# Casts of q's and k's parts moved from ScalarE to GpSimd, with two buffers, in an attention and mixture-of-experts kernel

**Profiler page.** How to read it: one execution, slowest core, us unless ns; L and a number is a source line. 1 busy time by engine, 2 the same in 40 slices (tenths; PEclk the granted TensorE clock), 3 DMA queues, 4 the chain that set the end, 5 groups by cost and what they waited for, 6 DMA issues and landing times. The chain is left out here.

```text
span 1134.0 us, 25932 instructions
## 1 busy us (share of the span) xinstructions
PE 949.8 (84%) x9149; PEld 734.8 (65%) x9149; DVE 826.1 (73%) x1735; ACT 762.5 (67%) x1932; POOL 722.9 (64%) x451
## 2 busy tenths in 40 slices
PE   3578998888898989889898989898986588879995
PEld 1456766666676766667666767666664466558884
DVE  5767888778787867776786878787876677636663
ACT  4467887778688868777786888787874356524442
POOL 3458667667776676585677767756740286746664
PEclk9689999999899989998998999999998599879998
DMA  6785555666565555556665655566660344212220
GB/s 231 154 161 131 114 112 121 149 140 142 126 142 118 113 131 116 126 125 139 130 145 116 149 115 114 131 129 139 142 152 19 139 148 123 79 44 61 70 62 13
DMA packets 71694, 136.38 MB, mean 120 GB/s; under 512 B 13168, under 2 KB 32502, under 8 KB 71312
## 3 DMA queue, kind: packets, MB, share of 16 engines
q1 hardware_dynamic: 68048, 128.39, 50.3%
q0 software_dynamic: 3520, 6.32, 1.9%
HBM read 20.85 MB, written 11.70 MB: 29 GB/s over the span
## 5 line engine op out<-in xcount | busy, mean ns | idle before, releaser
L653 DVE TENSOR_REDUCE negmax<-ps_s 128x1 f32<-128x128 f32 (+3 forms) x512 | 236.9, 483 | 146.6 <-PE ps_s L909 144.8
L906 PE MATMUL ps_s<-stack 128*128 128x128 f32 (+3 forms) x1024 | 265.8, 362 | 67.8 <-DMA stack<-halves 56.8
L484 ACT ACTIVATE probs<-ps_s,negmax 128x128 f32<-128x128 f32 (+3 forms) x512 | 270.0, 533 | 63.8 <-DVE negmax L653 62.5
L659 DVE TENSOR_TENSOR pt_lo<-ps_pt,pt_hi 128x384 f16<-128x384 f32 (+1 forms) x384 | 228.6, 595 | 42.0 <-ACT pt_hi L492 42.0
L918 PE MATMUL ps_pt<-ident,probs 128*128 128x128 f32 x1280 | 222.5, 289 | 25.2 <-ACT probs L484 24.0
L492 ACT CAST pt_hi<-ps_pt 128x384 f16<-128x384 f32 (+1 forms) x384 | 198.9, 518 | 2.3 <-PE ps_pt L918 1.9
L906 PEld LDWEIGHTS ps_s<-stack 128*128 128x128 f32 x1024 | 149.9, 198 | 76.7 <-DMA stack<-halves 65.5
L370 POOL TENSOR_TENSOR prod<-k_half,rope 128x1024 f32<-128x1024 f32 x64 | 151.6, 2387 | 70.7 <-ACT k_half L463 70.6
L932 PEld LDWEIGHTS ps_o<-v_parts,pt_hi 128*128 128x128 f16 x2560 | 147.8, 99 | 75.0 <-DVE pt_lo L659 26.4
L932 PE MATMUL ps_o<-v_parts,pt_hi 128*128 128x64 f16 x2560 | 166.5, 194 | 13.4 <-DVE pt_lo L659 13.1
L385 POOL TENSOR_TENSOR rot<-prod 128x1024 f32<-128x1024 f32 x62 | 147.0, 2387 | 20.9 <-DVE prod L612 16.1
(11 more groups left out here) (185 smaller groups left out, 1992.6 us busy)
## 6 DMA issues: line engine op xcount, KB each, us to landing
stack<-halves SPq DMA_DIRECT2D x512, 192.0 KB, 3.9
w_raw<-w_experts_dram SPq DMA_DIRECT2D x8, 768.0 KB, 4.9
routed<-zero_row SPq DMA_DIRECT2D x1, 2515.5 KB, 20.0
rows<-routed SPq DMA_DIRECT2D x39, 64.5 KB
xn<-xn_t SPq DMA_DIRECT2D x9, 256.0 KB, 4.3
xt_all<-xt SPq DMA_DIRECT2D x9, 256.0 KB, 4.0
rope<-rope_dram SPq DMA_DIRECT2D x1, 2048.0 KB, 9.6
xt_raw<-xt_all SPq DMA_DIRECT2D x8, 256.0 KB, 4.5
```

What stands on the lines that cost most here:

```text
L484: last = nc.scalar.activation(probs[u][:, cols], ps_s[:, j % 2, cols], ACT.Exp, bias=negmax[:, par, i, h:h + 1], accum_out=rowsum[:, par, ...
L653: last = nc.vector.tensor_reduce(negmax[:, par, i, h:h + 1], ps_s[:, j % 2, cols], AX_X, ALU.max, negate=True)
L659: nc.vector.tensor_tensor(pt_lo[u][:, :, :].rearrange("p k q -> p (k q)"), ps_pt[:, j % 2, 0:len(UNITS[u]) * P], pt_hi[u][:, :, :].rearran ...
L906: nc.tensor.matmul(ps_s[:, j % 2, cols], st[:, part, q0:q0 + P], st[:, 0, 0:w], start=(cols.start == 0 and part == 1), stop=False, skip_gr ...
```

**Old kernel.**

| | before |
|---|---|
| time, median of 3 runs | 1139.05 us (1132.92 to 1139.93) |
| profiled execution: time / span | 1135.83 us / 1134.0 us |
| TensorE busy | 949.8 us (84%) |
| VectorE busy | 826.1 us (73%) |
| ScalarE busy | 762.5 us (67%) |
| GpSimd busy | 722.9 us (64%) |
| granted TensorE clock, mean | 0.94 |

**Computes.**

```python
x = x + attention(layernorm(x), Wq, bq, Wkv, bkv, Wo, bo)   # 16 heads of 64, causal, rotary q and k
x = x + ffn(layernorm(x), ...)                              # shared GEGLU + one of 8 experts per token

# in attention, per head:
q, k = rope(q), rope(k)          # [t1*cos - t2*sin, t1*sin + t2*cos]
scores = where(causal, q @ k.T / sqrt(64), -inf)
out = softmax(scores) @ v
return out @ Wo + bo
```

**Modification.** The casts of the rotated q and k into `halves` go from ScalarE to GpSimd, and `halves` has two buffers, used in turn by the groups. The product of q's first half, which ScalarE biased into `qa_half` and GpSimd multiplied, is made by VectorE straight out of PSUM, as that of the second half was. The order of GpSimd's work in a group becomes: rotate, cast and low part of q, then normalisations, then products, rotation, cast and low part of k of the next group. The steps of the chunks move; the transposed input `xt` gets two buffers, and its transpose comes one group earlier. The raw weights share memory with the second buffer of `halves`.

```diff
-SLOT_OF = {QB: 0, OT0: 1, OT1: 2, LG: 3, BACK: 3, V01: 4, V23: 5, LNT: 6, WO: 7, QA: 8, KA: 9, KB: 10, LN2: 11}
+SLOT_OF = {QB: 0, OT0: 1, OT1: 2, BACK: 3, LNT: 7, QA: 4, KA: 5, KB: 6, WO: 8, V01: 9, V23: 10, LN2: 11, LG: 11}
...
-    qa_half = sb("qa_half", [P, SEQ], F32)
-    halves = sb("halves", [P, 2, 4, SEQ], F32R)
+    halves = [sb(f"halves{i}", [P, 2, 4, SEQ], F32R) for i in range(2)]
+    w_raw = halves[1][:, :, :, :].rearrange("p a k s -> p (a k s)").bitcast(F32)[:, 0:NG * (4 * P + GW)]
...
 # GpSimd
-            def q_first(G):
-
-                pool.wait_ge(qad, G - 1)
-                pool.wait_ge(radd, 2 * G)
-                nc.gpsimd.tensor_tensor(prod[:, 1, 0, :, :], qa_half[:, :].unsqueeze(1).broadcast_to([P, 2, SEQ]),
-                                        rope[:, 1, 0, :, :], ALU.mult).then_inc(qam, 1)
...
+            def high(G, kq):
+
+                pool.wait_ge(radd, 2 * G + kq + 1)
+                if G == 1:
+                    pool.wait_ge(wsplit, len(w_pieces))
+                if G > 1:
+                    for h in range(GROUP):
+                        pool.wait_ge(stacked[h], 64 * (G - 1))
+                nc.gpsimd.tensor_copy(halves[G % 2][:, :, kq, :], rot[:, kq, :, :]).then_inc(rhi, 1)
...
             def group_work(G, norm=None, norm2=None, next_k=True):
 
                 rotate(G, 1)
-                k_low(G)
+                high(G, 1)
+                q_low(G)
                 if norm is not None:
                     norm_rows(norm)
-                q_low(G)
                 if norm2 is not None:
                     norm2_rows(norm2)
                 if next_k:
-                    q_first(G + 1)
                     k_products(G + 1)
                     rotate(G + 1, 0)
+                    high(G + 1, 0)
+                    k_low(G + 1)
...
 # ScalarE
-                            if t == 2:
-                                high(G, 0, False)
-                            if t == 4:
-                                high(G, 1, False)
-                        if t == SLOT_OF[QA] and not (last and hg >= NG - 2):
-                            q_bias(G + 1, (hg + 2) % NG, chunk_at(b, hg, QA))
...
 # VectorE
                         if t == SLOT_OF[QB] and not tail:
-                            q_products(g + 1, 1, (hg + 1) % NG, chunk_at(b, hg, QB), False)
+                            q_products(g + 1, 1, (hg + 1) % NG, chunk_at(b, hg, QB, last), False)
+                        if t == SLOT_OF[QA] and not (last and hg >= NG - 2):
+                            q_products(g + 2, 0, (hg + 2) % NG, chunk_at(b, hg, QA, last), False)
```

More of the change, by code:

```diff
@@ L58, in chunks_of @@
     kinds += [] if last and hg >= GROUPS - 2 else [KA, KB, QA]
-    kinds += {1: [BACK, LN2], 2: [LG] if last else [LG, LNT]}.get(hg, [])
+    kinds += {1: [BACK, LN2] if last else [BACK, LN2, LNT], 2: [LG]}.get(hg, [])
     return sorted(kinds, key=lambda k: (SLOT_OF[k], -k))
@@ L96, in attention @@
     NG = GROUPS
-    w_raw = sb("aw_raw", [P, NG * (4 * P + GW)], F32)
     wqk_hi = sb("wqk_hi", [P, NG, 4, P], F16)
@@ L131, in attention @@
     wg_s = sb("wg_s", [P, EXPERTS], F32)
-    xt_hi = sb("xt_hi", [P, SEQ], F16)
-    xt_lo = sb("xt_lo", [P, SEQ], F16)
+    xt_hi = sb("xt_hi", [P, 2, SEQ], F16)
+    xt_lo = sb("xt_lo", [P, 2, SEQ], F16)
     k_half = sb("k_half", [P, 2, SEQ], F32)
-    qa_half = sb("qa_half", [P, SEQ], F32)
     prod = sb("prod", [P, 2, 2, 2, SEQ], F32)
     rot = sb("rot", [P, 2, 2, SEQ], F32)
-    halves = sb("halves", [P, 2, 4, SEQ], F32R)
+    halves = [sb(f"halves{i}", [P, 2, 4, SEQ], F32R) for i in range(2)]
     stack = [sb(f"stack{h}", [P, 3, SEQ], F32R) for h in range(GROUP)]
     v_parts = sb("v_parts", [P, 2, 2, QT, GW], F16)
+    w_raw = halves[1][:, :, :, :].rearrange("p a k s -> p (a k s)").bitcast(F32)[:, 0:NG * (4 * P + GW)]
     w_sum = sb("w_sum", [P, 2], F32)
@@ L204, in attention @@
         qmul = sem("qmul")
-        qad = sem("qad")
-        qam = sem("qam")
         radd = sem("radd")
@@ L278, in stack_head @@
                 for ab in range(2):
-                    src = halves[HALF * h:HALF * (h + 1), ab, :, :].bitcast(F32)
+                    src = halves[G % 2][HALF * h:HALF * (h + 1), ab, :, :].bitcast(F32)
                     dst = stack[h][HALF * ab:HALF * (ab + 1), :, :].bitcast(F32)
@@ L329, in _ @@
             pool.wait_ge(const, 5)
-            pool.sem_inc(qam, 1)
             def rstd_of(b):
@@ L371, in k_products @@
                                             rope[:, 0, ab, :, :], ALU.mult).then_inc(kmul, 1)
-            def q_first(G):
-                pool.wait_ge(qad, G - 1)
-                pool.wait_ge(radd, 2 * G)
-                nc.gpsimd.tensor_tensor(prod[:, 1, 0, :, :], qa_half[:, :].unsqueeze(1).broadcast_to([P, 2, SEQ]),
-                                        rope[:, 1, 0, :, :], ALU.mult).then_inc(qam, 1)
             def rotate(G, kq):
-                if kq:
-                    pool.wait_ge(qam, G)
-                pool.wait_ge(qmul if kq else kmul, G + 3 if kq else 2 * G + 2)
+                pool.wait_ge(qmul if kq else kmul, 2 * G + 2)
                 pool.wait_ge(rlo, 2 * (G - 1) + kq + 1)
@@ L386, in rotate @@
                                         ALU.add).then_inc(radd, 1)
+            def high(G, kq):
[6 more added lines that the diff above has]
+                nc.gpsimd.tensor_copy(halves[G % 2][:, :, kq, :], rot[:, kq, :, :]).then_inc(rhi, 1)
             def k_low(G):
                 pool.wait_ge(rhi, 2 * G + 1)
-                nc.gpsimd.tensor_tensor(halves[:, :, 3, :], rot[:, 0, :, :], halves[:, :, 0, :].bitcast(F32),
+                nc.gpsimd.tensor_tensor(halves[G % 2][:, :, 3, :], rot[:, 0, :, :], halves[G % 2][:, :, 0, :].bitcast(F32),
                                         ALU.subtract).then_inc(rlo, 1)
@@ L394, in q_low @@
                 pool.wait_ge(rhi, 2 * G + 2)
-                nc.gpsimd.tensor_tensor(halves[:, :, 2, :], rot[:, 1, :, :], halves[:, :, 1, :].bitcast(F32),
+                nc.gpsimd.tensor_tensor(halves[G % 2][:, :, 2, :], rot[:, 1, :, :], halves[G % 2][:, :, 1, :].bitcast(F32),
                                         ALU.subtract).then_inc(rlo, 1)
@@ L414, in batch @@
                     if not (last and hg == NG - 1):
-                        group_work(NG * b + hg + 1, b + 1 if hg == 1 and not last else None,
+                        group_work(NG * b + hg + 1, b + 1 if hg == 0 and not last else None,
                                    b if hg == 1 else None, not (last and hg == NG - 2))
@@ L422, in _ @@
             rotate(1, 0)
+            high(1, 0)
+            k_low(1)
             for b in range(BATCH):
@@ L431, in _ @@
             squares = rot[:, :, :, :].rearrange("p k h s -> p (k h s)").bitcast(BF16)
-            nc.scalar.activation(squares[:, 0:NG * (4 * P + GW)], w_raw[:, :], ACT.Square, accum_out=w_sum[:, 0:1]).then_inc(wsum, 1)
+            nc.scalar.activation(squares[:, 0:NG * (4 * P + GW)], w_raw, ACT.Square, accum_out=w_sum[:, 0:1]).then_inc(wsum, 1)
             def w_high(k):
@@ L441, in xt_high @@
                 act.wait_ge(chunk, m + 1)
-                nc.scalar.copy(xt_hi[:, :], ps_m[:, bank, :]).then_inc(xt_h, 1)
+                nc.scalar.copy(xt_hi[:, b % 2, :], ps_m[:, bank, :]).then_inc(xt_h, 1)
             def xt2_copy(b, at):
@@ L448, in xt2_copy, with high @@
                 nc.scalar.copy(xt2[:, :], ps_m[:, bank, :]).then_inc(xt2d, 1)
-            def high(G, kq, first):
+            def high(G, kq):
                 act.wait_ge(radd, 2 * G + kq + 1)
[L453 to L456, removed]
+                nc.scalar.copy(halves[G % 2][:, :, kq, :], rot[:, kq, :, :]).then_inc(rhi, 1)
             def k_bias(G, ab, hg, at, first):
@@ L463, in k_bias @@
                 nc.scalar.activation(k_half[:, ab, :], ps_m[:, bank, :], ACT.Identity, bias=bqk_s[:, hg, ab:ab + 1]).then_inc(kbd, 1)
[L465 to L469, removed]
             def v_first(G, c, par, at, first):
@@ L516, in batch @@
                                 if t == SLOT_OF[(V01, V23)[c]]:
-                                    v_first(G, c, (hg + 1) % 2, chunk_at(b, hg, (V01, V23)[c]), False)
-                            if t == 2:
-                                high(G, 0, False)
-                            if t == 4:
-                                high(G, 1, False)
-                        if t == SLOT_OF[QA] and not (last and hg >= NG - 2):
-                            q_bias(G + 1, (hg + 2) % NG, chunk_at(b, hg, QA))
+                                    v_first(G, c, (hg + 1) % 2, chunk_at(b, hg, (V01, V23)[c], last), False)
                         for kind in (KA, KB):
                             if t == SLOT_OF[kind] and not (last and hg >= NG - 2):
-                                k_bias(G + 1, kind, (hg + 2) % NG, chunk_at(b, hg, kind), False)
+                                k_bias(G + 1, kind, (hg + 2) % NG, chunk_at(b, hg, kind, last), False)
```

(45 more changed lines are left out.)

**Outcome.** The kernel now needs 7.7% less time.

The kernel after took 1047.9 us (median of 4 runs, 1043.48 to 1052.4), against 1135.99 us before in the same comparison: a ratio of 0.9226, 95% interval 0.9157 to 0.9295. The profiled execution took 1043.57 us with a span of 1041.8 us.

A forecast was written before the change was run, and what follows sets the result against it. Attention's lockstep was held up by late copies of q and k: 50 us gained there, 15 on ScalarE, 20 lost on VectorE, 45 net, plus a little from late normalisation groups, 1139 to about 1090 us, range 1063 to 1116.

The forecast's parts named there:

- The main cause: Attention groups: TensorE's 56.8 us in 32 waits for late q and k copies mostly goes; copies start at least 2.2 us earlier.
- the price of that wait: TensorE in attention: of 56.8 us of waits for the stack of q and k, 50 us gained.
- ScalarE, forecast at 15 us gained: ScalarE in attention: two casts of 1.04 us and one bias fewer per group, 0.5 us a group, 15 us gained.
- VectorE, forecast at 20 us lost: VectorE in attention: one added product of 1.27 us a group, about half hidden, 30 times 0.65, 20 us lost.
- the discount: VectorE and TensorE, both near 90% busy with shorter groups: a part of the gain taken as lost, no separate size.
- The strongest way to the other side: GpSimd's eight serial operations keep copies late, VectorE's 1.27 us lands in full, 38 us: 1177 us; over 1% slower: 0.05.

**Why the prediction was wrong: right in its cause, half in its size.**

The prediction said faster, because the copies of q and k into the stack, the operands of the scores, would no longer be late, and named 1090 us (1063 to 1116). The kernel took 1047.9 us: 88 us gained where 45 were forecast.

**The main cause** is the one it named. In the kernel before, TensorE waited 56.8 us for those copies, because ScalarE cast q and k only in fixed steps of its program. In one group of the kernel before, from the start of q's rotation to the first copy took 9.35 us; after the change it took 5.96. The prediction blamed the cast of q and left out the low part of k, 2.37 us on GpSimd, which waited for the cast of k and stood ahead of the low part of q; moving it to the group before is the largest piece of what was saved. With nothing changed in the kernel before but that the copies start early, from a tile that stands ready, it took 1046.45 us: 89 us less than before, the whole measured gain. With the kernel after unchanged but for copies that start 3.85 us later in each group, it took 1167.53 us, more than the 1135.99 of the kernel before.

**The step that failed is the price of that wait.** The prediction took the sum of the waits, 56.8 us, as the ceiling of what early copies can bring, and counted 50. They brought 89. The lateness alone accounts for that: with early copies and nothing else, TensorE lost not only the 56.8 us of waits but 28.6 us of busy time and 11.5 us of waits for exponentials, and attention ended 95.6 us earlier in the profiled execution. The accounts of the spans before and after the whole change show the same parts: of the 92.2 us between them, 53.4 are the wait for the copies, 31.7 are busy time of TensorE in the same 9149 matmuls, 23.9 are transposes that waited for exponentials, and 16.4 are lost again on new waits of the matmuls with V for the low part of the probabilities, which VectorE makes (53.4 + 31.7 + 23.9 - 16.4 = 92.6).

- The 31.7 us belong in large part to the clock. In the kernel before, a wait of 2.0 to 3.9 us had a stretch at 1.2 GHz at its end or right behind it, nine times between 100 and 722 us, some 41 us in all (seven were waits for the copies, two for exponentials); work at half speed loses at most half of that, about 20 us. The remaining 11 us were not taken apart; the ends of matmuls are modelled in such a trace. The Trainium skill, "TensorE: Matmul & The Clock Gate", section "HAM oscillation — how this bites in real kernels", tells of the same pattern: a wait for a DMA between bursts of matmuls throttles TensorE, and the next burst starts at half clock. The trace agrees: 0.60 and then 0.50 behind 3.27 us of waiting for a copy, and 1.00 from 74 to 774 us once the waits were gone. How much of the time the clock alone gives back was read from the rows; no run here changed it by itself.
- The 23.9 us are in part the same lateness, met a second time: late copies kept the single buffer busy that the casts write and the copies read, ScalarE's cast waited for it (11.1 us in 19 places in the kernel before), and the next exponential came late (in one place the cast waited 1.74 us and TensorE 2.33 us behind it). With early copies alone, and all of ScalarE's work in place, that wait of the casts was gone and TensorE's wait for exponentials fell from 24.0 to 12.5 us. With two casts per group put back on ScalarE as dead work, in the kernel after, it rose from 0.1 to 14.9 us: the other half is ScalarE's load itself.

**ScalarE, forecast at 15 us gained, was worth 8 to 13.** Two casts per group put back on ScalarE as dead work, in the kernel after, brought it to 1056.16 us, 8 us more; attention alone ended 12.9 us later in the profiled execution. The bias that also left ScalarE was not in that run, so 15 is not refuted.

**VectorE, forecast at 20 us lost, cost about 11.** With q's first product, 1.27 us on VectorE in each group, cut to a sixty-fourth of its columns, the kernel after took 1036.9 us, 11 us less; attention alone ended 9 us earlier. The forecast hid half of each product; about two thirds were hidden.

**No need for the discount shows.** The prediction held back part of the gain because TensorE and VectorE would both come near 90% busy. They came to 96% and 92% of attention, and the gain was there all the same. By the medians the measured terms add up to 86 us (89 and 8 gained, 11 lost), against 88; by the length of attention in one execution each, they add up to 99.5 (95.6 and 12.9 gained, 9.0 lost), against 91.9. So a loss of some 7 us where the terms overlap is not excluded, and the close sum of the medians is in part luck.

**The strongest way to the other side did not happen.** GpSimd's eight operations of a group were to end too late. The cast, taken at 2.37 us at most, took 1.04 us, and GpSimd waited 100.6 us in 31 places for VectorE's product of q before it rotated it: its work on k was done ahead every time. Nor did VectorE's product land in full: 38 us by that forecast, 11 measured. The Trainium skill, "GPSIMD Engine Reference", section "4.1 Engine selection", puts elementwise work with two inputs at about half of VectorE's speed there and work with one input at roughly line rate. The trace agrees for two inputs: 2.38 us for the rotation's sum of 1024 elements a partition on GpSimd against 1.21 us for the same sum on VectorE in the prologue. For one input it has the cast, 1.04 us on GpSimd as on ScalarE; no run has it on VectorE.

**What to carry to other kernels.**

A wait of TensorE that the profile shows is not the ceiling of what its removal brings (here 56.8 us of waits cost 89): look at the granted clock in short windows behind the longest waits, and at the busy time of the same instructions, and add what both show. When a buffer is late because one link of its chain sits in a fixed place of a busy engine's program, move that link to the engine that holds the links around it, and look at what else stands between the links in that engine's program: here the low part of k was the longest piece. To price the lateness before rebuilding anything, feed the consumer from a tile that stands ready: the results are then meaningless, but here that single edit gave the time of the whole change.

**What the runs showed of the hardware that was not expected.**

In a stream that keeps TensorE busy 89% of the time, the clock still went to 1.2 GHz nine times between 100 and 722 us, at waits of 2.0 to 3.9 us, and twenty times with the copies held back; after the change not once in 700 us. Not every late copy brought one: in the kernel before, behind 100 us, the seven waits for the stack of 2.05 us or more stood at a fall and the others, of 1.91 us or less, did not; with the copies held back, some waits of 2.6 us had none. The conversion to fp32r costs GpSimd no more than ScalarE, 1.04 us for 128x1024 elements, 0.44 of a two-input operation of the same size on GpSimd.
